# Semaphores per group and a new division of eight PSUM banks between a cross-attention layer and the later layers of two batch groups

**Profiler page.** How to read it: one execution, slowest core, us unless ns; L and a number is a source line. 1 busy time by engine, 2 the same in 40 slices (tenths; PEclk the granted TensorE clock), 3 DMA queues, 4 the chain that set the end, 5 groups by cost and what they waited for, 6 DMA issues and landing times.

```text
span 448.0 us, 6454 instructions; the slowest of 8 cores (441.7 to 448.0 us)
## 1 busy us (share of the span) xinstructions
PE 344.1 (77%) x2430; PEld 241.0 (54%) x2430; DVE 221.9 (50%) x489; ACT 179.7 (40%) x487; POOL 122.2 (27%) x128
## 2 busy tenths in 40 slices
PE   3888998966999877869678996898636557549693
PEld 2755665634766444656446674586225346326482
DVE  1465545465378956368485404349742245363202
ACT  1277677643354473465346622042203132121222
POOL 0053562454601150343273500500000131150100
PEclk9999999997999998998999998599865785765588
DMA  7969300000000000000000000000000000000000
GB/s 168 262 205 308 121 1 1 1 2 0 0 2 1 1 1 0 1 0 2 2 0 1 1 0 1 0 2 0 0 2 0 0 1 0 1 0 25 1 0 25
DMA packets 6511, 12.82 MB, mean 29 GB/s; under 512 B 3408, under 2 KB 5584, under 8 KB 5968
## 3 DMA queue, kind: packets, MB, share of 16 engines
q1 hardware_dynamic: 6480, 12.40, 9.6%
HBM read 11.87 MB, written 0.52 MB: 28 GB/s over the span
## 4 chain that ended last, share of the span: by engine, by line
PE 49%; issue 20%; DVE 17%; ACT 6%; POOL 5%; DMA 2%; SPq 1%; DVEq 0%; POOLq 0%; ACTq 0%
PE psum L467 7%; PE psum L525 6%; PE psum L508 6%; PE psum L490 6%; PE psum L777 4%; DVE av L1337 4%; PE psum L784 3%; PE psum L531 2%; ACT p L872 2%; DVE av L1343 2%; PE psum L461 2%; DVE nm L1229 2%; PE psum L519 2%; DMA fold_w<-in_wts_dram 2%; PE psum L631 1%
## 5 line engine op out<-in xcount | busy, mean ns | idle before, releaser
L1075 POOL TENSOR_TENSOR p<-p,rs 128x512 f32<-128x512 f32 x64 | 66.6, 1060 | 99.8 <-DVE rs L1237 99.8
L872 ACT ACTIVATE p<-psum,nm 128x256 f32<-128x256 f32 x128 | 59.3, 477 | 26.8 <-DVE nm L1229 22.2
L1229 DVE TENSOR_REDUCE nm<-psum 128x2 f32<-128x512 f32 x64 | 41.9, 680 | 20.8 <-PE psum L467 20.5
L490 PE MATMUL psum<-wts,p 128*128 128x128 f32 x256 | 41.8, 294 | 4.3 <-ACT pt L829 2.5
L467 PE MATMUL psum<-c_n,q 64*128 64x256 f32 x128 | 40.6, 442 | 4.3 <-ACT p L872 3.3
L467 PE MATMUL psum<-c_w,q 64*128 64x256 f32 x128 | 40.7, 443 | 3.2 <-ACT p L872 3.2
L490 PEld LDWEIGHTS psum<-wts,p 128*128 128x128 f32 x256 | 29.9, 148 | 21.1 <-issue 15.5
L829 ACT ACTIVATE pt<-psum 128x512 f32<-128x512 f32 x48 | 28.5, 599 | 31.5 <-PE psum L490 31.4
L1080 POOL TENSOR_TENSOR rstd<-ve,nhalf 128x2 f32<-128x2 f32 x10 | 7.0, 696 | 125.4 <-DVE ve L1267 125.4
L508 PE MATMUL psum<-pt,v 128*64 128x256 f32 x256 | 34.8, 398 | 0.8 <-ACT pt L829 0.8
L467 PEld LDWEIGHTS psum<-c_n,q 64*128 64x128 f32 x128 | 23.9, 207 | 9.9 <-ACT p L872 4.9
(11 more groups left out here) (204 smaller groups left out, 661.3 us busy)
## 6 DMA issues: line engine op xcount, KB each, us to landing
wts<-in_wts_dram SPq DMA_DIRECT2D x1, 3072.0 KB, 17.9
wts<-in_wts_dram SPq DMA_DIRECT2D x1, 2240.0 KB, 18.0
wts<-in_wts_dram SPq DMA_DIRECT2D x1, 1664.0 KB, 10.0
wts<-in_wts_dram SPq DMA_DIRECT2D x1, 1536.0 KB, 10.8
fold_w<-in_wts_dram SPq DMA_DIRECT2D x2, 384.0 KB, 6.2
x_n<-in_x_dram SPq DMA_DIRECT2D x4, 128.0 KB, 4.4
c_n<-in_ctx_dram SPq DMA_DIRECT2D x4, 128.0 KB, 4.6
c_w<-in_ctx_dram SPq DMA_DIRECT2D x4, 128.0 KB, 4.7
```

The costliest lines, as they stand in the source:

```text
L490: last = tr(turn_bank(i)[:, kt * C + qt * P:kt * C + (qt + 1) * P], p0[:, i % 4, qt, kt * P:(kt + 1) * P], ident)
L872: last = A(p0[:, i % 4, qt, :], use_banks(u)[e][:, qt * C:(qt + 1) * C], ACT.Exp, bias=nm0[:, i % 8, qt:qt + 1], accum_out=rs0[:, i % 8, q ...
L1075: GT(p, p, rs0[:, i % 8].unsqueeze(2).to_broadcast([P, 2, C]), ALU.mult).then_inc(l0_div, 1)
L1229: V.tensor_reduce(nm0[:, i % 8, :], two(use_banks(u)[e]), AX, ALU.max, negate=True).then_inc(l0_max, 1)
```

**Starting point.**

| what | value |
|---|---|
| median of 3 runs | 450.17 us (449.56 to 451.26) |
| the profiled execution's own time | 449.9 us |
| span of the profiled core | 448.0 us |
| TensorE (PE) busy | 344.1 us (77%) |
| VectorE (DVE) busy | 221.9 us (50%) |
| ScalarE (ACT) busy | 179.7 us (40%) |
| GpSimd (POOL) busy | 122.2 us (27%) |
| mean granted TensorE clock of the 8 cores | 0.874 to 0.889 |

**Task.**

```python
def _L0(input, context, ...):          # 8 heads of 64 channels, 256 x 256 scores
    xn = norm over (channels, positions) of one sample, times gamma, plus beta
    q = Wq @ xn + bq; k, v = Wkv @ context + bkv
    att = softmax(q^T k)
    return input + Wo^T @ (att @ v) + bo

def _L1(x, state, ...):                # RWKV block
    xa = ln(x); sx = shift(xa) - xa
    # five mixtures by a low-rank tanh, then w (decay), r, k, v, g
    s = k v^T + w * s                  # scan over 64 tokens, 32 heads of 8
    x = x + (groupnorm(r . (faaaa k v^T + s)) * g) @ Wo.T
    return x + sigmoid(xr2 @ fWr.T) * (square(relu(xk2 @ fWk.T)) @ fWv.T)

def _L2(hidden, encoder, ...):         # 16 heads of 16
    x = x + self_attention(ln(x)); x = x + cross_attention(ln(x), encoder)
    return x + gelu(ln(x) @ w1 + b1) @ w2 + b2

def _L3(h, ctx, ...):                  # one head of 256
    return h + alpha * softmax(q k^T / 16) v @ w_o^T
```

**Modification.**

- `WIDE` (4 pairs, all) takes the place of half the pairs in `G_USES` and `G_HEADS`: layer 0 uses eight banks for all four pairs.
- `main(0)` on TensorE waits for all of layer 0 (`l0_x1` at `WIDE`) before it first writes to bank 4.
- 26 kinds of semaphores (`OWN`: those of the layer norms, the attentions and some around them) exist once for each group, and group 1 counts its own from zero.
- The memsets on GpSimd, which were a stream of their own, run ahead of all streams.
- All four lists in `TURNS` are new: layer 0 comes first nearly undivided, and the steps of `main(0)` and `main(1)` alternate behind it.

```diff
+WIDE = 4
-G_USES = len(USES) // NG
+G_USES = len(USES) * WIDE // ALL
-G_HEADS = len(HEADS) // NG
+G_HEADS = len(HEADS) * WIDE // ALL
...
+OWN = ("ln_var", "ln_rstd", "ln_xh", "ln_T", "ln_out", "plus", "s_p", "mskd", "mbias", "sub", "pexp", "pt_p", "pt_a", "pt_v",
+       "av_p", "cx", "cxT_p", "cxT", "ao_p", "ao", "qkv_p", "q_T", "rkv_p", "ctx_p", "ctx_x", "gn_p")
...
 TURNS = dict(
     tensor=(
...
-        (1, 1), (4, 1), (3, 1), (4, 1), (2, 1), (4, 4), (2, 2), (4, 1), (2, 1), (4, 1), (3, 2), (4, 2), (5, 2), (4, 1), (5, 47), (4, 1), (5, 5),
-        (4, 1), (5, 17),
+        (2, 2), (1, 2), (2, 2), (3, 2), (1, 1), (2, 1), (1, 1), (2, 1), (3, 1), (2, 1), (3, 1), (2, 1), (3, 2), (2, 4), (3, 2), (4, 1), (5, 2),
+        (4, 1), (5, 1), (4, 2), (5, 1), (4, 2), (5, 1), (4, 2), (5, 1), (4, 8), (5, 1), (4, 3), (5, 1), (4, 3), (5, 6), (4, 1), (5, 2), (4, 1),
+        (5, 3), (4, 1), (5, 4), (4, 1), (5, 1), (4, 1), (5, 2), (4, 1), (5, 1), (4, 1), (5, 2), (4, 1), (5, 1), (4, 2), (5, 1), (4, 1), (5, 2),
...
         sem = {n: new_sem(n) for n in PER}
+        of_second = {n: new_sem(n + "1") for n in OWN}
 
         def on(g, name):
-            return sem[name]
+            return of_second[name] if g and name in OWN else sem[name]
 
         def at(g, name, k):
-            return sem[name], max(0, g * PER[name] + k)
+
+            return on(g, name), max(0, k if name in OWN else g * PER[name] + k)
...
                 if g == 0:
                     yield from before_main()
+                if g == 0:
+                    pe.wait_ge(l0_x1, WIDE)
                 turn(g, R[g][0], xh[g], "ln_T", ("ln_xh", 1))
...
-            def constants():
-                pool.memset(nhalf[:], -0.5)
...
-                pool.wait_ge(const_p, 4)
-                yield
+            pool.memset(nhalf[:], -0.5)
...
+            pool.wait_ge(const_p, 4)
...
-            in_turns((constants(), l0_norms(), l0_divide(), main(0), main(1)), TURNS["gpsimd"])
+            in_turns((l0_norms(), l0_divide(), main(0), main(1)), TURNS["gpsimd"])
```

More of the change, by code:

```diff
@@ L98 @@
 )
+OWN = ("ln_var", "ln_rstd", "ln_xh", "ln_T", "ln_out", "plus", "s_p", "mskd", "mbias", "sub", "pexp", "pt_p", "pt_a", "pt_v",
+       "av_p", "cx", "cxT_p", "cxT", "ao_p", "ao", "qkv_p", "q_T", "rkv_p", "ctx_p", "ctx_x", "gn_p")
 TURNS = dict(
     tensor=(
[11 rows of a table removed]
[12 rows of a table added]
     ),
     scalar=(
[8 rows of a table removed]
[8 rows of a table added]
     ),
     gpsimd=(
-        (0, 1), (1, 1), (2, 3), (1, 1), (0, 1), (2, 31), (3, 1), (0, 1), (2, 2), (3, 3), (2, 2), (3, 2), (2, 10), (3, 2), (2, 1), (3, 1), (2, 1),
-        (3, 2), (2, 2), (3, 2), (2, 1), (3, 2), (2, 1), (3, 2), (2, 1), (3, 2), (2, 5), (3, 2), (2, 4), (4, 22),
+        (0, 2), (1, 52), (2, 1), (1, 12), (3, 2), (2, 5), (3, 5), (2, 1), (3, 1), (2, 1), (3, 2), (2, 5), (3, 4), (2, 2), (3, 1), (2, 3), (3, 1),
+        (2, 1), (3, 4), (2, 2), (3, 2),
     ),
     vector=(
[9 rows of a table removed]
[11 rows of a table added]
     ),
@@ L1042, in _ @@
             GT = nc.gpsimd.tensor_tensor
-            def constants():
-                pool.memset(nhalf[:], -0.5)
-                pool.memset(eps16[:], EPS / 16).then_inc(const_p, 1)
-                yield
[L1048 to L1059, removed]
-                pool.wait_ge(const_p, 4)
-                yield
+            pool.memset(nhalf[:], -0.5)
+            pool.memset(eps16[:], EPS / 16).then_inc(const_p, 1)
+            pool.memset(wsh[0][:, :, :, 0:1], 0.0).then_inc(const_p, 1)
+            for g in range(NG):
+                pool.memset(vbd[g][:], 0.0)
+                last = pool.memset(vbd2[g][:], 0.0)
+            last.then_inc(const_p, 1)
+            pool.wait_ge(const_p, 3)
+            for g in range(NG):
+                for v in (vbd, vbd2):
+                    pool.memset(v[g][0:L, :, :, 0, D2:KV], 1.0)
+                    last = pool.memset(v[g][L:P, :, :, 1, D2:KV], 1.0)
+            last.then_inc(const_p, 1)
+            pool.wait_ge(const_p, 4)
             def l0_norms():
```

**Estimate beforehand.** The prediction took layer 0 on eight banks, then TensorE's work for both groups at an 85 to 90% busy share, to bound the kernel: 193 + 195 = 388 us, with 370 to 408 us as the range.

**After the run.** The edit saved 16.6% of the run time.

The changed kernel takes 376.25 us (median of 4 runs) where the kernel before takes 450.72 us in the same comparison. The ratio is 0.834, with a 95% interval of 0.827 to 0.841: it is faster by 17%. Three of the four runs lie between 373.92 and 377.61 us; in the fourth, at 416.39 us, one die's cores stood at a lower granted clock (0.80 to 0.82), and such runs are left out of every ratio here and of the times of the experiments.

What follows compares the result with a forecast made beforehand.

Steps and rivals of the forecast that it cites:

- layer 0's end, "near 193 us": Layer 0, finished first on eight banks: its second half was to cost some 80 to 85 us and end near 193 us.
- the pair, 195 us: Both groups' later layers side by side behind layer 0: 190 to 200 us, from 170 us of TensorE at 85 to 90% busy.
- The memsets ahead: GpSimd's memsets before its first norm: they fall into an idle gap of 11.8 us and cost at most 2 us.
- The rival: Later layers: the groups' chains hold each other up, TensorE's clock stays low, pair 265 us, kernel 458 us; chance of slower 0.04.

**Why the prediction was right.**

The forecast was 388 us, with 370 to 408; measured were 376 us. The direction, the mechanism (finish layer 0 first on eight banks, then let the two groups fill each other's gaps) and the range held. The sum had two terms, and both were mis-sized: layer 0 ended 33 us before the forecast, and the pair of groups took 21 us more than it. That the total missed by 12 us only is in part luck, since the two errors cancel.

**The main cause.** The kernel fell from 450 to 376 us because two things changed together: the later layers of the two groups run side by side, and layer 0's second half runs on eight banks. Each group's later layers are a serial chain that leaves TensorE idle and its clock low. Run side by side, two such chains fill each other's gaps. With the changed kernel's layer 0 kept and group 1 put wholly behind group 0, the kernel took 518.3 us (one run) against 376: the groups needed 173 + 184 = 357 us instead of 216. That is about 141 us. Some 61 us of it are TensorE's busy time for the same instructions, 239 us against 178, since the granted clock rose from 0.71 and 0.64 to 0.92. The other 80 us are TensorE's idle time, 118 us against 38.

**What it costs elsewhere, and the banks.** Before, group 0's chain lay under layer 0's second half, so the pairing is bought by giving that up. Even with four banks in that half it pays by 35 us, and once group 0 no longer holds the other four banks, layer 0 can have them, which pays by another 35 us. With layer 0's steps in their old order and the groups side by side the kernel took 417.3 us with four banks in that half and 382.8 us with eight, where the kernel before took 451.9 us on the same chip; the half itself took 103 and 70 us. So of the gain 35 us come with the pairing (with the semaphores per group and the memsets ahead), 35 us with the banks and some 7 us with layer 0's new order. The split holds for this path of changes; another order of them would share it otherwise.

**The step that failed: layer 0's end, "near 193 us".** It ended at 159.6 us. The forecast took the first half's length from a window that ended at 110 us. TensorE's timeline of before has the half's last value products (line 508) at 94.3 to 96.3 us, and then, behind one group of transposes, a gap of 6 us and steps of group 0's chain:

```profile
94.26 2.03 PE L508 MATMUL psum<-pt,v 128*64 128x256 f32 x16
96.22 0.66 PE L490 MATMUL psum<-wts,p 128*128 128x128 f32 x4
102.91 1.11 PE L519 MATMUL psum<-wts,xh 128*128 128x128 f32 x4 [6.03 <-DVE xh L1271]
```

A window only says that something ended inside it. The 14 us counted twice: the second half was priced as the first half without the start-up, 80 to 85 us, and by the same rule it comes to an estimated 69 us from the 96 us. With layer 0's steps in their old order on eight banks it took 70 us, and layer 0 ended at 165.8 us; the new order took some 6 us more off. In the changed kernel itself the first 128 value products end at 100.7 us, and the other 128 at 159.6 us.

**The step that failed the other way: the pair, 195 us.** The forecast priced the two groups together at TensorE's work, 170 us at a full clock, over a busy share of 85 to 90%. The pair took 216 us: TensorE's work was 178 us (317.5 us in all less 139.5 us up to layer 0's end), and its busy share 83%. The forecast had noted that where VectorE leads the pair needs longer unless the groups stand in different stages, but put nothing for it into the sum; in the changed kernel's trace both groups are often in the same kind of stage. Between 300 and 320 us TensorE is busy for 12.5 of 20 us and VectorE for 17.6, and between 340 and 360 us TensorE for all 20 and VectorE for 1.5. Less work for VectorE gave little of the 21 us back. With 8 us of VectorE's work taken out of the scans, that part became some 3 us shorter, and TensorE went to 28.5 of 30 us busy. With 8 us taken out of the attentions' maxima, that part became 2 us shorter: VectorE's subtractions grew from 13.6 to 16.8 us in all, beside GpSimd's bias additions, which ran without a gap for 13 us. What makes up the rest of the 21 us stays open.

**The memsets ahead** on GpSimd were to cost at most 2 us. They end at 6.2 us, and GpSimd then stands idle for 7.7 us until VectorE releases its first norm, so they cost nothing that the profile shows. No run priced them alone.

**The rival**, that the chains would hold each other up and the pair take 265 us, did not come about: the pair took 216 us. Whether a mild form of it is part of the 21 us above the forecast is not shown.

Not priced alone are the semaphores that exist once for each group. A shared count needs all of group 0's signals of a kind ahead of group 1's, which the new orders do not give. By the code, the semaphores per group are thus what allows the pairing in the attentions; no run shows it.

**What to carry to other kernels.**

Two serial chains that each leave the main engine a third idle are worth trying beside each other, even if one of them has to be taken from under other work: here the idle main engine was paid twice, with 80 us of waiting and, at the lower clock, with 61 us of longer busy time. When work moves, ask which resource it had been denied while it was shared; here four more PSUM banks for layer 0's second half were worth 35 us, as much as the pairing's net gain. Take the end of a stage from the last row of the timeline and not from the edge of a window, and when two streams are paired, look at whether they meet in the same stage before you use the sum of busy times.

**What the runs showed of the hardware.**

VectorE and GpSimd slow each other in some operations. In the changed kernel, on one core of a second profile of it, VectorE's subtraction of the row maxima (`av <- av, mx`, 128x512, f32) has two inputs in SBUF and took 0.69 us alone, and up to 1.71 us while GpSimd's additions ran. The maximum over the same tile, with one input, took 0.67 to 0.69 us throughout. GpSimd's addition (128x512) took between 1.26 and 1.73 us. The Trainium skill, "SBUF — State Buffer", section "SBUF: two separate sides", states that the two engines share a pair of ports under an exclusive lock, and that a VectorE operation with two SBUF inputs takes part in it against a GpSimd operation that reads SBUF. This case's traces agree: of VectorE's two operations only the one with two inputs became slower, from 0.69 to as much as 1.71 us.

Two levels of TensorE's clock show in the rows below. Eight products of the same shape (128x128 by 128x256) took 1.89 us at the full clock and 3.78 us at the lower one:

```profile
245.94 3.78 PE L542 MATMUL psum<-wts,yy 128*128 128x256 f32 x8 [1.01 <-DVE yy L1386]
249.52 2.85 PE L536 MATMUL psum<-kvrg,wts 128*128 128x256 f32 x8
252.21 1.89 PE L542 MATMUL psum<-wts,kvrg 128*128 128x256 f32 x8
```

(changed kernel, TensorE's timeline; the middle row holds the rise.) TensorE had waited for 2.6 and 1.0 us shortly before the slow row. The Trainium skill, "TensorE: Matmul & The Clock Gate", section "What's actually happening", has the same two levels, 1.2 and 2.4 GHz; the factor of two between the rows agrees.
